# A recommender tower: list two ahead of list one in 64-column strips, and the first group laid between V's rows

## The diff under test

- Quarter 1 looks up 7 fields on TensorE instead of 5, the two new ones first, and gathers 2 fewer.
- The six copies that lay the first group of quarter 0 stand one by one behind V's rows 18 to 23, instead of in a block ahead of row 16.
- In quarters 1 to 3 all four steps of list two come first, then the eight of list one; list one's strips are 64 columns wide instead of 32 (quarter 0 had both already).
- The first MLP layer of the quarter before stands behind step 1 of list two (was: step 0), the second behind step 0 of list one (was: step 3 of list two, behind step 3 of list one).
- All four dense copies are made by ScalarE, three of them between the list copies of quarter 0 (were: by VectorE ahead of `fold_v`).
- `fold_v` makes the rows of the last group first; TensorE turns the weights in that order, and waits for two masked candidates of quarter 1 ahead of it.
- The loads of quarter 2's ids and of the MLP weights wait for the first step of list one.

```diff
-MARKED = (NALL, NS, NALL, NALL)
+MARKED = (NALL, NALL - 1, NALL, NALL)
-FETCH_AT, LAY_AT = 8, 16
+FETCH_AT, LAY_AT = 8, 18
...
-        LISTS = [(two, n) for n in range(T1) for two in (False, True) if not two or n < T2]
-        LISTS_OF = ([(False, n) for n in range(T1)] + [(True, n) for n in range(T2)], LISTS, LISTS, LISTS)
-        FIRST_AFTER, SECOND_AFTER, THIRD_AFTER = (True, 0), (True, 3), (False, 7)
+        LISTS_OF = [[(two, n) for two in ((True, False) if q else (False, True)) for n in range(T2 if two else T1)]
+                    for q in range(NQ)]
+        FIRST_AFTER, SECOND_AFTER, THIRD_AFTER = (True, 1), (False, 0), (False, 7)
...
+        ONE_ORDER = [*range(A0, F + 1, 4), *range(0, A0, 4)]
+        UNFOLDED = len(turns) - A0 // 4
...
+        def in_order(q):
+            n = len(marked(q))
+            return [*range(NS, n), *range(NS)] if q == 1 else list(range(n))
...
             load_rows(1)
+            sp.wait_ge(sum1_filled, 1)
             load_rows(2)
...
-                for j, f in enumerate(marked(q)):
+                for j in in_order(q):
...
+                    if q == 1 and j == NS:
+                        pe.wait_ge(d_out, M1)
...
-                strip = HC if q else 2 * HC
+                strip = 2 * HC
...
             def turn_weights():
                 pe.wait_ge(ident_made, 1)
-                pe.wait_ge(d_out_late, M1 - 1)
-                pe.wait_ge(sum2_out, T2)
-                pe.wait_ge(v_folded, 2)
+                pe.wait_ge(masked_ready, until(1) + len(marked(1)) - NS)
                 for n, (sources, _, _) in enumerate(turns):
+                    if n == 0:
+                        pe.wait_ge(v_folded, 2)
+                    if n == UNFOLDED:
+                        pe.wait_ge(v_folded, 4)
...
+            def copy_dense(m):
+                act.wait_ge(d_filled, m + 1)
+                nc.scalar.activation(dense_h1[:, m, :], bank[4 + m][:, 0:(NQ - 1) * P], ACT.Identity,
+                                     bias=bt1[:, m:m + 1]).then_inc(d_out, 1)
...
-                    lay(0, 0)
                 act.wait_ge(v_filled, l + 1)
                 nc.scalar.activation(at(vmat, l * NCOL, (1, NCOL)), bank[l % 4][:, 0:NCOL], ACT.Copy).then_inc(v_out, 1)
+                if LAY_AT <= l < LAY_AT + 2 + NG:
+                    lay_piece(0, 0, l - LAY_AT)
...
+                        if q == 0 and n % 2 and n < 2 * M1 - 1:
+                            copy_dense(n // 2 + 1)
...
             first_group(0)
+            ones_of(1)
             second_group(0)
             last_group(0)
-            ones_of(1)
-            for m in range(1, M1):
-                dve.wait_ge(d_filled, m + 1)
-                nc.vector.tensor_scalar(dense_h1[:, m, :], bank[4 + m][:, 0:(NQ - 1) * P], bt1[:, m:m + 1], None,
-                                        ALU.add).then_inc(d_out_late, 1)
-            fold_v(False)
-            fold_v(True)
+            fold_v()
             fetch(1)
```

More of the change, by code:

```diff
@@ L144, in build @@
         masked_0, masked_1, masked_2 = (a[:, o:o + n * RP * K].rearrange("p (f b k) -> p f b k", f=n, b=RP) for a, o, n in (
-            (wgt1[:].rearrange("p a c -> p (a c)"), 0, NALL), (emb_t[:].rearrange("p a f t -> p (a f t)"), 0, NS),
+            (wgt1[:].rearrange("p a c -> p (a c)"), 0, NALL), (emb_t[:].rearrange("p a f t -> p (a f t)"), 0, MARKED[1]),
             (v_or_prod_1, SQ * NP, NALL)))
@@ L193, in build @@
         d_out = sem("d_out")
-        d_out_late = sem("d_out_late")
         h1_summed = sem("h1_summed")
@@ L252, in build @@
         three = [w1_pairs[:, UV:UV + ROWS3], w1_pairs[:, UV + ROWS3:NCOL]]
+        ONE_ORDER = [*range(A0, F + 1, 4), *range(0, A0, 4)]
         turns = [(sources[i:i + 4], wgt, i)
-                 for sources, wgt in ((both, wgt2), (three, wgt3), (one, wgt1)) for i in range(0, len(sources), 4)]
+                 for sources, wgt, order in ((both, wgt2, range(0, HALF2, 4)), (three, wgt3, (0,)), (one, wgt1, ONE_ORDER))
+                 for i in order]
+        UNFOLDED = len(turns) - A0 // 4
         def columns_of(src):
@@ L370, in candidates_of @@
                         pe.wait_ge(z2_ready, q - 1)
-                    n = ROWS[f] // RP
+                    n = ROWS[SMALL[j]] // RP
                     nc.tensor.matmul(candidates(q, j), hot_of_quarter[q][0:n, j * P:(j + 1) * P], table_sb[0:n, j],
@@ L435, in list_one @@
             def list_one(q, n):
-                if n == 0:
-                    pe.wait_ge(one_ready, q + 1)
-                    pe.wait_ge(last_diag_ready, q + 1)
-                strip = HC if q else 2 * HC
+                strip = 2 * HC
                 n1 = q * T1 + n
@@ L475, in z_of @@
                 pe.wait_ge(sum1_out, (q + 1) * T1)
[L476 to L479, removed]
+                for l in (*range(A0, F), *range(A0)):
+                    if q == 0 and l < A0 and l % 4 == 0:
+                        pe.wait_ge(turned_out, UNFOLDED + l // 4 + 1)
+                    mm = nc.tensor.matmul(z2_bank[:, 0:P], wgt1[:, l, :], sums1[:, l, :], start=False, stop=(l == A0 - 1))
                 mm.then_inc(z2_filled, 1)
@@ L548, in _ @@
                     candidates_of(q + 1)
+                pe.wait_ge(one_ready, q + 1)
+                pe.wait_ge(last_diag_ready, q + 1)
                 for two, n in LISTS_OF[q]:
@@ L603, in copy_y, with lay_piece @@
                                      y_out.rearrange("o (t g) -> o t g", g=NG), ACT.Copy).then_inc(y_ready, 1)
-            def lay(q, c):
+            def lay_piece(q, c, i):
                 n, l0 = N_OF[c], (U0, V0, A0)[c]
@@ L613, in columns, with lay @@
                     return at(prods[q % 2], 2 * o, (2, n), (2 * NP, SQ // 2), (1, 2))
[L615 to L621, removed]
+                if i == 0:
+                    return nc.scalar.activation(columns(RAW + l0), fields(slice(0, P)), ACT.Copy)
+                if i == 1:
+                    return nc.scalar.activation(columns(LIST1[c]), fields(slice(0, P)), ACT.Square)
+                g = i - 2
+                rows = slice(g * SQ, (g + 1) * SQ)
+                return nc.scalar.activation(diag[rows, q % 2, :, l0:l0 + n, g].rearrange("p t f b -> p f t b"),
+                                            fields(rows), ACT.Copy)
+            def lay(q, c):
+                for i in range(int(c == 2), 2 + NG):
+                    last = lay_piece(q, c, i)
                 return last
@@ L666, in _ @@
             act.wait_ge(hot_ready, 1)
-            act.wait_ge(d_filled, 1)
-            nc.scalar.activation(dense_h1[:, 0, :], bank[4][:, 0:(NQ - 1) * P], ACT.Identity, bias=bt1[:, 0:1]).then_inc(d_out, 1)
+            copy_dense(0)
             for q in range(NQ):
@@ L801, in relu_h1 @@
                 if q == 0:
-                    dve.wait_ge(d_out, 1)
-                    dve.wait_ge(d_out_late, M1 - 1)
+                    dve.wait_ge(d_out, M1)
                 h1 = h1_sb[:].rearrange("p m s -> p (m s)")
@@ L817, in fetch @@
                     dve.wait_ge(last_diag_ready, 1)
-                for j, f in enumerate(marked(q)):
-                    dve.wait_ge(candidates_filled, until(q) + j + 1)
+                for i, j in enumerate(in_order(q)):
+                    dve.wait_ge(candidates_filled, until(q) + i + 1)
                     nc.vector.tensor_tensor(masked[:, j], candidates(q, j).rearrange("p (b k) -> p b k", k=K),
-                                            at(mask[:, f - OF, q], 0, (1, RP), (0, K)), ALU.mult).then_inc(masked_ready, 1)
+                                            at(mask[:, SMALL[j] - OF, q], 0, (1, RP), (0, K)), ALU.mult).then_inc(masked_ready, 1)
                 dve.wait_ge(masked_ready, until(q + 1))
@@ L832, in fetch @@
                 dve.wait_ge(fetch_steps, 3 * q + 3)
-                for i, n in ((NS, NSV), (0, NS)) if len(marked(q)) > NS else ((0, NS),):
+                for i, n in ((NS, len(marked(q)) - NS), (0, NS)):
                     o = ORDER.index(SMALL[i]) * K
@@ L890, in last_group, with fold_v, pieces @@
                 square(q, 2, NA2 // 2, NA2 // 2).then_inc(one_ready, 1)
-            def fold_v(second):
+            def fold_v():
                 dve.wait_ge(v_out, F)
-                if second:
-                    dve.wait_ge(v_folded, 1)
-                def pieces(n):
+                def pieces(n, second):
                     for d, i, count, round_ in pair_pieces(n):
@@ L902, in pieces @@
                             yield d * n + i, count, *((i, j) if second else (j, i))
[L904 to L923, removed]
+                def last_group_rows(second):
+                    for o, count, l, f in pieces(NU, second):
+                        add(at(vmat, A0 * NCOL + o, (LIST1[1], 2), (1, count), (NCOL, NA2)),
+                            at(vmat, l * NCOL + XCOL + f, (NU * (NCOL + 1), 2), (NCOL + 1, count), (NUV, NA2)))
@@ new lines, in other_rows @@
+                def other_rows(second):
```

(23 more changed lines are left out.)

## The computation

```python
# B = 512 samples, 26 fields, K = 32
e = stack([tbl_f[ids[:, f]] for f in range(26)], axis=1)         # 512 x 26 x 32
def cin(x_prev, x0, W, b):
    return einsum('bik,bjk,hij->bhk', x_prev, x0, W) + b[None, :, None]
x1 = cin(e, e, W1, b1)                                           # 128 maps
x2 = cin(x1, e, W2, b2)                                          # 128 maps
z = sum(concatenate([x1, x2], axis=1), axis=-1)                  # 512 x 256
h = maximum(concatenate([z, dense_ctx], axis=1) @ W_top1 + b_top1, 0)
h = maximum(h @ W_top2 + b_top2, 0)
y = h @ W_top3                                                   # 512 x 1
```

## The kernel as it stood

| what | before |
|---|---|
| measured time, median of 3 | 147.09 us (145.05 to 148.59) |
| time of the profiled execution | 146.02 us |
| its span | 144.2 us |
| TensorE (PE) busy | 135.9 us, 94% |
| VectorE (DVE) busy | 94.1 us, 65% |
| ScalarE (ACT) busy | 86.0 us, 60% |
| GpSimd (POOL) busy | 81.2 us, 56% |
| granted TensorE clock, mean | 0.988 |
| share of TensorE in the chain that ended last | 82% |

### Profiler output for the unedited kernel

One profiled execution on the slowest core, in us unless ns is written; L12 is line 12 of the kernel. 1 busy time (PEld: TensorE's weight loads), 2 busy tenths in 40 slices (PEclk: granted clock), 3 DMA queues, 4 the chain that ended last, 5 costly groups with the idle time before them and its releaser, 6 DMA issues.

```text
span 144.2 us, 5295 instructions
## 1 busy us (share of the span) xinstructions
PE 135.9 (94%) x2284; PEld 117.8 (82%) x2284; DVE 94.1 (65%) x284; ACT 86.0 (60%) x185; POOL 81.2 (56%) x81
## 2 busy tenths in 40 slices
PE   5999994998899899999989999999999998999993
PEld 5866662566899689968979998799999998999991
DVE  3797995999999999879997673994875020000000
ACT  4979478579666298764369963026989226360132
POOL 4777877777888788777878777777820000000000
PEclk9999999689999999999999999999999999999999
DMA  4999763101000511611015110000410000310000
GB/s 100 305 272 324 210 228 88 18 9 16 14 13 17 113 30 40 125 24 16 14 18 122 19 27 14 14 14 18 115 28 12 0 7 5 82 36 14 7 0 1
DMA packets 10780, 9.12 MB, mean 63 GB/s; under 512 B 3238, under 2 KB 9443, under 8 KB 10756
## 3 DMA queue, kind: packets, MB, share of 16 engines
q1 hardware_dynamic: 7924, 6.65, 17.3%
q0 software_dynamic: 2400, 1.23, 5.5%
q10 hardware_dynamic: 432, 0.88, 1.9%
HBM read 6.99 MB, written 0.00 MB: 48 GB/s over the span
## 4 chain that ended last, share of the span: by engine, by line
PE 82%; ACT 6%; DVE 6%; DMA 2%; issue 2%; ACTq 0%
PE bank L449 19%; PE bank L479 16%; PE bank L372 11%; PE bank L431 8%; PE bank L397 7%; PE bank L527 4%; ACT diag L620 4%; PE bank L474 4%; PE bank L462 3%; PE bank L502 2%; DMA w_sb<-in_w 2%; PE bank L503 2%; DVE wgt L795 2%; PE bank L535 1%; PE bank L543 1%
## 5 line engine op out<-in xcount | busy, mean ns | idle before, releaser
L345 POOL DMA_INDIRECT emb<-in_tbl,idx x75 | 80.5, 1073 | 23.9 <-issue 22.6
L573 ACT ACTIVATE sums<-bank 128x432 f32<-128x432 f32 x32 | 16.8, 534 | 20.6 <-PE bank L449 20.4
L620 ACT ACTIVATE diag<-emb_t 32x256 f32<-32x256 f32 (+1 forms) x48 | 24.1, 502 | 0.4
L479 PE MATMUL bank<-sums,wgt 128*128 128x128 f32 x208 | 23.9, 275 | 0.0
L479 PEld LDWEIGHTS bank<-sums,wgt 128*128 128x128 f32 x208 | 23.5, 192 | 0.0
L397 PE MATMUL bank<-w_pairs,sums 128*128 128x352 f32 x52 | 17.8, 501 | 2.0 <-ACT v_or_prod L661 1.9
L795 DVE TENSOR_TENSOR v_or_prod<-v_or_prod 128x40 f32<-128x40 f32 (+19 forms) x71 | 18.2, 337 | 0.3
L397 PEld LDWEIGHTS bank<-w_pairs,sums 128*128 128x128 f32 x52 | 10.6, 207 | 8.6 <-ACT v_or_prod L661 2.5
L449 PE MATMUL bank<-diag,v_or_prod 128*32 128x108 f32 x512 | 15.4, 263 | 0.4 <-issue 0.4
L661 ACT ACTIVATE v_or_prod<-bank 128x352 f32<-128x352 f32 x26 | 11.6, 465 | 6.2 <-PE bank L397 4.3
L449 PE MATMUL bank<-diag,prod 128*32 128x108 f32 (+1 forms) x384 | 14.1, 262 | 1.1 <-ACT diag L620 1.1
(11 more groups left out here) (99 smaller groups left out, 190.9 us busy)
## 6 DMA issues: line engine op xcount, KB each, us to landing
sums<-sums_raw SPq DMA_DIRECT2D x8, 160.0 KB
emb<-in_tbl,idx POOLq DMA_INDIRECT x75, 2.8
wt<-in_W_top SPq DMA_DIRECT2D x2, 512.0 KB, 10.7
ids_row<-in_ids_of SPq DMA_DIRECT2D x3, 320.0 KB, 6.7
sums<-in_w_t SPq DMA_DIRECT2D x1, 640.0 KB, 7.0
gram<-sums_raw SPq DMA_DIRECT2D x40, 8.0 KB
table_sb<-in_tbl SPq DMA_DIRECT2D x4, 140.0 KB
sums<-in_w_t ACTq DMA_DIRECT2D x1, 512.0 KB
```

The lines of the kernel that those rows point to most:

```text
L345: nc.gpsimd.indirect_dma_start(out=emb[:, q, f * K:(f + 1) * K], out_offset=None, in_=tables[ORDER[f]], in_offset=bass.IndirectOffsetOnAxi ...
L479: mm = nc.tensor.matmul(z2_bank[:, 0:P], wgt1[:, l, :], sums1[:, l, :], start=False, stop=(l == F - 1))
L573: nc.scalar.activation(sums1[:, :, n * G1 * NG:(n + 1) * G1 * NG].rearrange("p l (t g) -> p l t g", g=NG), sum1_banks[n % 3][:, 0:G1 * W1] ...
L620: last = nc.scalar.activation(diag[rows, q % 2, :, l0:l0 + n, g].rearrange("p t f b -> p f t b"), fields(rows), ACT.Copy)
```

## Forecast, written ahead of the run

From about 36 us TensorE's ordered work and a few late hand-overs bound the kernel, ScalarE before that. Terms -1.9 + 1.2 - 0.9 + 2.3, less about 0.9, gave -0.2 us; forecast 146.6 us, between 143.8 and 148.9.

## Measured

The edit cost 4.3% of the run time.

| what | before | after |
|---|---|---|
| measured time, median | 147.09 us (145.05 to 148.59) | 153.10 us (151.99 to 154.45) |
| ratio to before, 95% interval | | 1.043 (1.028 to 1.058) |
| span of the profiled execution | 144.2 us | 151.4 us |
| lists of quarter 0, start to end | 36.49 to 46.07 us | 33.88 to 49.75 us |
| candidates of quarter 1, end | 48.96 us | 55.39 us |

The stage times are read from the chain that ended last. TensorE starts its lists 2.6 us earlier, and at the end of quarter 0's lists it is 3.7 us late. The delay grows to 6.4 us by the end of quarter 1's candidates and by 1 us more in quarter 1; from there on it stays within half a microsecond.

A forecast was written before the change was run, and what follows sets the result against it.

The forecast's parts named there:

- the prediction's sum: Whole kernel: -1.9 + 1.2 - 0.9 + 2.3 = +0.7 us, less about 0.9 us for two stalls, giving -0.2 us.
- the two short stalls: TensorE's interleaved lists: two short stalls were to go with the interleaving, saving about 0.9 us.
- First group between V's rows: Before quarter 0's lists: copies no longer in a block, so the lists start some 1.9 us earlier.
- Two more fields on TensorE: Quarter 1's candidates: five fields took 2.89 us, so two more add 1.2 us.
- VectorE's wait of 1.40 us for gathers: Quarter 1 on VectorE: its 1.40 us wait for the last gathers should go, as two gathers go.
- List one in strips of 64: Quarters 1 to 3: wider strips save 0.3 us a quarter, 0.9 us in all.
- The second layer waits some 2.3 us in quarter 1: Second MLP layer moves ahead of 2.4 us of list one; TensorE waits some 2.3 us for VectorE's ReLU.
- about 1 us more or nothing: Behind the second layer's new wait: a falling clock may cost about 1 us more or nothing.
- The strongest way to the other side: Quarter 1: VectorE 2 us earlier, new wait mostly vanishes, about 144 us; faster by over 2% had chance 0.23.

## Looking back

### Why the prediction was wrong

Forecast was no change, 146.6 us between 143.8 and 148.9, with 0.11 on slower. Measured was 153.1 us, slower by 4.3%.

**The main cause of the slowdown is the line that lets SyncE wait for list one's first step before it loads quarter 2's ids and the MLP weights.** Those 1.5 MB now pass while TensorE needs its next packet of code (16 KB), and the packet does not move until they are nearly through (no packet on its queue from 36 to 44.6 us). TensorE stood still for 5.14 us in the middle of list two, and the lower clock behind that cost about 2.6 us more (1.0 in list two, 1.6 in the candidates: 5.64 us where the same seven took 4.05 with the loads early). That line alone made the kernel before slower by 2.6% (1.026, 1.016 to 1.036); taking it out of the changed kernel took its ratio from 1.043 to 1.016, some 4 us; late loads of a third of the bytes left a hole of 1.56 us.

**The second cause is the second MLP layer ahead of three steps of list one.** TensorE comes to it before VectorE has the ReLU of quarter 1 ready and waits 1.7 us. With the loads early the wait was 1.94 us, and in the profiled execution the clock fell behind it; moving the layer back behind step 3 then took 2.5 us off (148.01 to 145.53 us), 1.8 us of it between executions with the same mean clock. This wait was in the prediction's sum; the loads were not.

With both undone, what is left of the change makes no difference clear of noise (0.998, 0.994 to 1.001). The clock may hide part of it: among executions with a mean granted clock of 0.986 to 0.988 the median was 146.3 us before and 145.6 us with both undone, but six of ten ran at 0.998 or above before and only one of ten here. Where the clock fell in the other nine is not known.

Point by point:

- *The step that failed is the sum: it has no term for the late loads.* The prediction opens with "the end is set by the work in its order and by the few places where another engine hands it something late". It looked at what TensorE waits for by semaphore, and not at what brings TensorE its code. The line stood in the list of what changed, and was not priced. The trace of before held the signs: 1.5 MB that ended ahead of the lists, and a queue marked "instruction" that went on to the end. Even the two short stalls that the prediction put down to the interleaved steps (0.40 us up to 73.64 us, 0.48 us up to 122.60 us) stand there as "issue", and each ended 2.4 us after a packet of that queue began, as the 5.14 us did (2.5 us): they look like late code too, which no run tested.
- *First group between V's rows, 1.9 us earlier:* too large. The lists began 2.6 us earlier, and the wait of 1.9 us for ScalarE went. But part of the 5.52 us for six rows was a low clock in that one execution: with only the loads late, the kernel before had the same wait (2.0 us) and took 3.83 us for those six rows. There, from the rows behind the first candidates to the lists took 18.96 us, against 17.91 us with both causes undone: 1.0 us at full clock. The rest went into the wait for ScalarE ahead of the lists, which grew from 1.1 to 2.3 us.
- *Two more fields on TensorE, 1.2 us:* held where the clock was full: with both causes undone seven took 3.98 us against 2.89 for five, so 1.1 us. VectorE's wait of 1.40 us for gathers went with both causes undone; with only the loads early it was still 0.76 us.
- *List one in strips of 64, 0.9 us, and the two short stalls, 0.9 us:* too large. In the run with both causes undone, quarters 1 to 3 took 14.30, 14.07 and 14.07 us from the first list step to the third layer's end, against 14.87, 13.89 and 14.56 before: 0.9 us in all, half of what was counted.
- *The second layer waits some 2.3 us in quarter 1, later quarters have slack:* held, with 1.7 us (1.94 us with the loads early), and quarters 2 and 3 showed no such wait.
- *The sum without the loads, -0.2 us:* too low as well. (It gives 146.9 us; the 146.6 us of the forecast has no term for the rest.) With the loads early the rest of the change measured 148.01 us against 146.19 us of the kernel before beside it, 1.8 us slower. The first group and list one gave 1.8 us less than counted, and a fallen clock behind the new wait, which stood outside the sum as "about 1 us more or nothing", cost 1.4 us in the profiled execution.
- *The strongest way to the other side* was sought in a faster kernel, VectorE 2 us earlier. The large miss lay on the slower side, which got 0.11.

### What to carry to other kernels

A bulk load that nobody waits for is not free to be moved: before moving one, ask which other DMA traffic falls in its new place, and count an engine's code among it, above all TensorE's, which has the most (3,808 of the 4,538 instructions in the trace of the changed kernel). An idle stretch put down to "issue" in the middle of a run of like instructions, at the same instruction in each variant, is looked up in the queues marked "instruction" first. And when a stage is moved forward, read when its input is ready, not only how long the stage takes: here a layer that had been just in time waited 1.7 to 1.9 us.

### What the runs showed of the hardware that was not expected

- TensorE's code packet of 16 KB waited until nearly all the late loads were through. In the changed kernel with the loads early it moved at 37.9 us; with a third of the bytes late it moved at 41.8 us, with all of them at 44.7 us, though the DMA engines were busy for only 71% of the 8.6 us before that and a packet of the other instruction queue passed in them. TensorE went on 2.3 to 2.5 us after the packet began, in all three executions with such a hole (47.24, 47.88 and 44.08 us). That the loads held the packet up is shown; by what mechanism within the DMA engines is not.
- A wait of about 2 us on TensorE was followed by the lower clock in two profiled executions (1.9 us in the kernel before, 1.94 us in the changed kernel with the loads early) and by the full clock in others (2.0 us in the kernel before with the loads late; 1.7 us in the changed kernel, and 2.3 us ahead of its lists). Which of the two follows is not explained by these runs. The lower clock cost 1.4 us in the second layer alone (3.41 against 2.05 us).
